# Four transformer layers on 8 cores: how the query and key parts of heads 0 and 1 reach the stacks, and the order of the work around them

## The chip, the cores and the metric

The kernel runs on all 8 cores of one Trainium2 chip. Each core has a matrix engine (TensorE, PE in the profile), VectorE (DVE), ScalarE (ACT), GpSimd (POOL) and SyncE (SP), which here only issues transfers, and 16 DMA engines that move them. The engines run on their own and wait for each other through semaphores. The metric is the device time of the slowest core in microseconds (us).

## The reference

The input x has 2 batches of 1024 tokens of 288 values. Four layers follow each other, each with its own weights, with 16 heads of 18 values and a hidden width of 1152:

```python
ada = silu(c) @ W_ada + b_ada                       # 6 x 288 values per batch
shift1, scale1, gate1, shift2, scale2, gate2 = split(ada, 6)
h = layernorm(x) * (1 + scale1) + shift1
q, k, v = heads(h @ W_qkv + b_qkv)                  # 16 heads of 18
attn = softmax(q @ k.T / sqrt(18))
x = x + gate1 * ((attn @ v) @ W_proj + b_proj)
h = layernorm(x) * (1 + scale2) + shift2
x = x + gate2 * (gelu(h @ W_fc1 + b_fc1) @ W_fc2 + b_fc2)
```

In layers 1, 2 and 4 of the text (`l` = 0, 1, 3 in the code) attention runs over the 1024 tokens of a batch. In layer 3 (`l` = 2, CROSS) it runs over the 16 heads of a token.

## The kernel before, in words

Four cores share a batch. Each computes layers 1 to 3 for all 1024 tokens and layer 4 for its own 256. Tokens lie on partitions in 8 tiles of 128; activations are transposed by TensorE, and float32 products are made of a high and a low part.

**Parts and stacks.** The 576 query and key columns of a layer are computed in 5 chunks of rows (`CHUNKS`, the last has 64 rows), each of up to 1024 tokens. Each chunk is cut into three bfloat16 parts: ScalarE writes the high part (`first_part`, L942), VectorE the remainder (L1231), ScalarE the second part (L949), VectorE the third (L1236). SyncE stores the high part twice and the other two once into `parts_scratch` in DRAM (L620, L622), and loads from there into two stacks, `q_stack` (`q_last` in layer 4) and `k_stack` (L602). A stack has, for a head, 54 rows of the large products, 10 rows of masks and negated maxima, and from row 64 on 54 rows of the small products; for odd heads large and small are exchanged. The stacks are loaded by groups of heads: in layers 1 and 2 heads 0 to 1, 2 to 5, 6 to 9, 10 to 13, 14 to 15, in layer 4 four groups of four. The rows of masks come as broadcasts from `rows_scratch` (L584, L585). There are four buffers for parts (`SLOTS`), so chunk 4 (`e` = 4) takes the buffer of chunk 0 when its stores have landed. These buffers lie over the probabilities and other tiles, so ScalarE waits for every store before its small activation (L970) and the exponentials behind it (L989).

**Attention.** A pass covers two heads (four in layer 4; in layers 1 and 2 the first pass is cut into two halves of the tokens). For a pass TensorE computes scores from the 54 large rows alone (L1617) and VectorE takes their maxima (L1251). The maxima of a pass are transposed (L1624), cut into two parts on VectorE (L1261, L1263: `neg_parts`, "split") and sent by SyncE into the query stack (L646). Only then come the scores proper over all 118 rows (L1648), the exponentials (L989) and the weighted values (L1662). The list `AUX` orders this auxiliary work: the maxima of the first pass, its split and a few maxima of the second pass ("spare": 2, in layer 4 four) stand ahead of the first scores, the rest is spread over the turns of the passes. Value tiles (the product with the value weights, 8 per layer, copied by ScalarE at L954) stand around the first maxima; `keep_awake` issues small matmuls on the identity, so that the clock of TensorE doesn't fall. GpSimd loads and splits the other weights of a layer from the point on where the last store of chunk 3 has landed.

**Order.** Every engine's order is written out by hand. SyncE's queue is one list: for each chunk its high store, a wait for its third part, its low store; behind chunk 0 (in layer 4 behind chunk 1) the loads of the first group; then, per pass, a wait for the split, the negated maxima, and the next group.

## Time and profile before

| | us |
|---|---|
| median of 3 runs (lowest, highest) | 1107.48 (1107.09, 1109.64) |
| the profiled execution | 1104.92 |
| its span on the slowest core | 1103.1 |
| spans of the 8 cores | 1090.2 to 1103.1 |
| busy: PE, DVE, ACT, POOL | 959.7, 667.0, 510.5, 207.8 |

All durations come from the profiled execution, whose span is from the first to the last instruction on its slowest core. A busy TensorE isn't a TensorE at its peak; its clock has two levels, 1.2 and 2.4 GHz, and the profile shows the level as a share of the full one. An engine's idle time costs only where it stands on the chain that ended last.

### The profile page before, as it was taken

What the parts mean: (1) busy time and instruction counts of PE and PEld (TensorE: products, weight loads), DVE (VectorE), ACT (ScalarE), POOL (GpSimd) and SP (SyncE); (2) the same over time, 40 slices, a digit from 0 to 9 for tenths busy, and PEclk for the clock granted to TensorE, in tenths of its full rate; (3) what the DMA queues carried; (4) which work ended last, traced back from release to release, by engine and by line L of the source; (5) the groups of instructions that cost most, each with busy time, mean ns of one, the idle gap of its engine ahead of it and who ended that gap; (6) DMA issues with size and microseconds to landing.
All of it is one profiled execution on the core that took longest, in us unless ns stands there. A gap on an engine that the chain in (4) does not pass through costs nothing.

```text
span 1103.1 us, 15467 instructions; the slowest of 8 cores (1090.2 to 1103.1 us)
## 1 busy us (share of the span) xinstructions
PE 959.7 (87%) x6210; PEld 556.4 (50%) x6210; DVE 667.0 (60%) x1090; ACT 510.5 (46%) x906; POOL 207.8 (19%) x211
## 2 busy tenths in 40 slices
PE   1768999999879997999999989995689989984987
PEld 1553222222368874222222267884578778872346
DVE  4556888887293766788888365561512373755823
ACT  1423476777722542457777844511122233440763
POOL 2006710000020002660000000003592000003740
PEclk9978999999999998999999999997555699995998
DMA  7264510000230046621000054019420400035400
GB/s 159 62 201 137 148 66 1 1 1 1 55 117 1 1 81 193 178 93 34 1 2 1 1 135 55 1 36 185 91 77 1 118 34 1 1 94 168 129 17 11
DMA packets 33883, 74.20 MB, mean 67 GB/s; under 512 B 5587, under 2 KB 9887, under 8 KB 33812
## 3 DMA queue, kind: packets, MB, share of 16 engines
q1 hardware_dynamic: 28020, 56.01, 18.9%
q0 software_dynamic: 5792, 17.21, 6.9%
q8 instruction: 49, 0.80, 0.3%
q14 instruction: 22, 0.18, 0.1%
HBM read 56.74 MB, written 16.31 MB: 66 GB/s over the span
## 4 chain that ended last, share of the span: by engine, by line
PE 69%; DVE 14%; DMA 9%; SPq 3%; ACT 3%; issue 2%; POOL 1%; DVEq 0%; POOLq 0%; ACTq 0%
PE ps L1405 13%; PE ps L1662 12%; PE ps L1648 12%; PE ps L1617 8%; DVE maxima L1251 5%; PE ps L1530 3%; PE ps L1758 3%; PE ps L1760 3%; PE ps L1759 3%; DMA k_stack<-parts_scratch 2%; PE ps L1391 2%; PE ps L1378 2%; DMA parts_scratch<-parts 2%; PE ps L1544 1%; DMA c_v<-heads_scratch 1%
## 5 line engine op out<-in xcount | busy, mean ns | idle before, releaser
L1251 DVE TENSOR_REDUCE maxima<-ps 128x2 f32<-128x1024 f32 x288 | 340.3, 1221 | 89.2 <-PE ps L1617 89.0
L989 ACT ACTIVATE prob<-ps 128x512 f32<-128x512 f32 x576 | 308.5, 601 | 153.4 <-PE ps L1648 151.8
L1662 PE MATMUL ps<-prob,V 128*32 128x512 f32 (+1 forms) x1280 | 173.5, 562 | 0.7 <-ACT prob L989 0.4
L1648 PE MATMUL ps<-q_stack,k_stack 118*128 118x512 bf16 x512 | 162.5, 386 | 6.5 <-ACT prob L989 4.5
L1648 PEld LDWEIGHTS ps<-q_stack,k_stack 118*128 118x128 bf16 x512 | 38.5, 97 | 179.3 <-ACT prob L989 127.3
L1617 PE MATMUL ps<-k_stack,q_stack 54*128 54x512 bf16 x592 | 107.9, 390 | 12.0 <-DMA k_stack<-parts_scratch 8.1
L1008 ACT ACTIVATE hid<-ps 128x512 f32<-128x512 f32 (+1 forms) x63 | 35.7, 567 | 88.9 <-PE ps L1405 77.1
L1758 PE MATMUL ps<-w_hi,hid_hi 128*128 128x288 f32 x234 | 71.3, 305 | 0.0
L1760 PE MATMUL ps<-w_lo,hid_hi 128*128 128x288 f32 x234 | 69.0, 295 | 0.0
L1759 PE MATMUL ps<-w_hi,hid_lo 128*128 128x288 f32 x234 | 69.0, 295 | 0.0
L1617 PEld LDWEIGHTS ps<-k_stack,q_stack 54*128 54x128 bf16 x592 | 24.5, 93 | 86.0 <-issue 59.4
L1314 DVE TENSOR_TENSOR hid_lo<-hid,hid_hi 128x512 fp32r<-128x512 f32 (+1 forms) x63 | 40.8, 652 | 35.0 <-ACT hid_hi L1013 34.9
L1405 PE MATMUL ps<-hT_hi,w_hi 128*128 128x512 f32 (+1 forms) x126 | 50.4, 400 | 13.0 <-ACT hid L1008 7.8
L1205 DVE TENSOR_TENSOR x<-x,ps 128x288 f32<-128x288 f32 x50 | 22.0, 452 | 54.9 <-PE ps L1761 47.2
L1391 PE MATMUL ps<-ident,H 128*128 128x128 f32 (+1 forms) x228 | 34.2, 310 | 23.9 <-DVE H L1113 23.9
L880 ACT CAST hT_hi<-ps 128x512 fp32r<-128x512 f32 (+1 forms) x40 | 21.0, 566 | 72.5 <-PE ps L1391 72.4
L1662 PEld LDWEIGHTS ps<-prob,V 128*32 128x32 f32 x1280 | 27.3, 108 | 45.3 <-issue 25.4
L1405 PE MATMUL ps<-hT_lo,w_hi 128*128 128x512 f32 (+1 forms) x126 | 48.9, 388 | 0.0
L707 POOL TENSOR_SCALAR mods<-mods 128x576 f32<-128x576 f32 x2 | 3.3, 1658 | 241.4 <-DMA mods<-mods_scratch 241.4
L1405 PE MATMUL ps<-hT_hi,w_lo 128*128 128x512 f32 (+1 forms) x126 | 48.8, 387 | 0.0
L780 POOL DMA_DIRECT2D raw<-w_proj x3 | 2.6, 859 | 237.7 <-DMA parts_scratch<-parts 237.7
L685 POOL TENSOR_TENSOR w_lo<-raw,w_hi 128x768 fp32r<-128x768 f32 (+1 forms) x24 | 45.9, 1912 | 2.0
(177 smaller groups left out, 1645.8 us busy)
## 6 DMA issues: line engine op xcount, KB each, us to landing
k_stack<-parts_scratch SPq DMA_DIRECT2D x48, 216.0 KB
q_stack<-parts_scratch SPq DMA_DIRECT2D x32, 216.0 KB
ada_tile<-ada_w SPq DMA_DIRECT2D x3, 1944.0 KB
raw<-w_fc POOLq DMA_DIRECT2D x12, 432.0 KB, 4.1
parts_scratch<-parts SPq DMA_DIRECT2D x16, 288.0 KB
raw<-w_fc POOLq DMA_DIRECT2D x12, 384.0 KB, 5.3
raw<-w_qkv SPq DMA_DIRECT2D x8, 432.0 KB, 12.5
heads_scratch<-stage SPq DMA_DIRECT2D x6, 504.0 KB
```

Of the source, the lines that this page charges most:

```text
L685: nc.gpsimd.tensor_tensor(lo, src, hi.bitcast(F32), ALU.subtract).then_inc(pool_chain, 1)
L989: nc.scalar.activation(prob[:, turn % 2, k], ps[:, u % 3], ACT.Exp, scale=ATTN_SCALE).then_inc(exp_done, 1)
L1251: nc.vector.reduce_max(dst, ps[:, bank:bank + 2], AX_X).then_inc(aux_free, 1)
L1314: nc.vector.tensor_tensor(hid_lo[:, i % FC, 0:width], hid[:, i % 2, 0:width], hid_hi[:, i % FC, 0:width].bitcast(F32), ALU.subtract).then_ ...
L1391: ins = nc.tensor.transpose(dst, src, ident[:])
L1405: ins = nc.tensor.matmul(dst, s, m, start=(n == 0), stop=(n == len(stationary) - 1))
L1617: ins = nc.tensor.matmul(ps[:, bank + j], q_of(l, r, h0 + j, slice(t * P, (t + 1) * P)), k_stack[r, h0 + j, half * HALF:(half + 1) * HALF] ...
L1648: ins = nc.tensor.matmul(ps[:, u % 3, j * width:(j + 1) * width], k_stack[0:SROWS, head, kc * P:(kc + 1) * P], q_of(l, slice(0, SROWS), he ...
L1662: ins = nc.tensor.matmul(ps[TILE_HEADS * j:TILE_HEADS * (j + 1), 7, 0:width], V[:, kc, head * VW:head * VW + TILE_HEADS], prob[:, turn % 2 ...
L1758: nc.tensor.matmul(bank, hid_hi[:, c, cols], w2_hi[:, c], start=(c == 0), stop=False)
L1759: nc.tensor.matmul(bank, hid_lo[:, c, cols], w2_hi[:, c], start=False, stop=False)
L1760: nc.tensor.matmul(bank, hid_hi[:, c, cols], w2_lo[:, c], start=False, stop=False)
```

## The change

It has seven parts.

- Layers 1, 2 and 4: the large rows of heads 0 and 1 (in layer 4 heads 0 to 3) are copied from the parts buffers straight into the stacks (`direct`), the high part when it is there, the second when it is there. From `parts_scratch` come only their small rows. The maxima of the first pass wait for `direct_loaded` instead of the group's load.
- SyncE: the first group is loaded behind chunk 2's stores. In layers 1 and 2 then come chunk 3's high store, the second group, chunk 4's high store, the negated maxima of pass 0 (in layer 1 the broadcast of the modulation ahead of them), the low stores of chunks 3 and 4, and the third group. In layer 4 all stores come first, then the second group, then the negated maxima.
- The negated maxima's high part is sent before the wait for the low part.
- TensorE: the first maxima product stands ahead of the last half of chunk 4, the other maxima and the value tiles alternate one by one behind it; one run of `keep_awake` matmuls (nine) between the value tiles is gone. Bank numbers change with it.
- VectorE: one maximum ahead of the remainder of chunk 4; the third parts of chunks 3 and 4 behind the first split (in layer 4 behind the second maximum).
- The start: VectorE's weight remainders wait for each copy of ScalarE alone, and ScalarE's bias copy of layer 1 stands behind the first high parts.
- Layer 1: the mask rows are stored in DRAM ahead of the second piece of the modulation, and the mask rows' broadcasts wait for the modulation's copy.

Core of the diff:

```diff
@@ sync engine @@
+                def direct(e, part):
+                    m = CHUNKS[l][e]
+                    for (which, r0, heads, h0), _, _ in chunk_pieces(l, m):
+                        if h0:
+                            continue
+                        stack, cols = (k_stack if which else queries), columns_of(l, which)
+                        for head in range(STAGE_HEADS[l]):
+                            row = r0 - m * P + head
+                            first = LOW * (head % 2)
+                            src = parts[e % SLOTS][row:row + (HD - 1) * heads + 1:heads, part:part + 1, 0:cols]
+                            if which:
+                                if part == 0:
+                                    sp.dma_start(stack[first + 2 * HD:first + TERMS, head, 0:cols], src[:, 0]).then_inc(direct_loaded, 16)
+                                row = first + 1 - part
+                                sp.dma_start(stack[row:row + 2 * HD - 1:2, head, 0:cols], src[:, 0]).then_inc(direct_loaded, 16)
+                            elif part == 0:
+                                sp.dma_start(stack[first:first + 2 * HD, head, 0:cols], src.broadcast_to([HD, 2, cols])).then_inc(direct_loaded, 16)
+                            else:
+                                sp.dma_start(stack[first + 2 * HD:first + TERMS, head, 0:cols], src[:, 0]).then_inc(direct_loaded, 16)
...
+                for e in range(3):
+                    store_high(e)
+                    store_low(e)
+                wait_stored(range(FIRST_CHUNKS[l]))
+                load_group_rows(0)
+                if l == LAST:
...
+                else:
+                    store_high(3)
+                    wait_stored([1])
+                    load_group_rows(1)
+                    store_high(4)
+                    if l == 0:
+                        load_mods(0, 1)
+                    load_neg(0)
+                    store_low(3)
+                    store_low(4)
+                wait_stored(range(1, NM))
+                load_group_rows(2)
@@ scalar engine @@
                     if e >= SLOTS:
 
                         act.wait_ge(stored[e % SLOTS], stores(l, e % SLOTS, e - SLOTS + 1))
+                        act.wait_ge(direct_loaded, 16 * before("direct", l + 1))
...
             high_parts(0, 0, 0, HALF)
+            split_bias(0)
@@ vector engine @@
-                dve.wait_ge(wq_chain, 7 * l + 3)
+                dve.wait_ge(wq_high, 3 * l + 1)
                 rows = slice(2 * REST, XROWS)
                 nc.vector.tensor_tensor(wq_x[rows], raw_x[rows], wq_x[rows].bitcast(F32), ALU.subtract).then_inc(wq_chain, 1)
                 for i in range(2):
+                    dve.wait_ge(wq_high, 3 * l + 2 + i)
...
+                    for e in range(1, 4):
+                        second_rest(e)
+                        third_part(e - 1)
                     for n, item in enumerate(AUX[l]):
+                        if n == 1:
+                            second_rest(4)
+                        if n == (2 if l == LAST else AUX[l].index(("split", 0)) + 1):
+                            third_part(3)
+                            third_part(4)
@@ tensor engine @@
                     for n in range(1 + wide[NM - 1]):
+                        if n == wide[NM - 1]:
+                            first_maximum()
                         chunk(NM - 1, n)
...
-                            if i == 0:
+                            if p == 0 and i == 0:
+                                pe.wait_ge(direct_loaded, 16 * before("direct", l + 1))
+                            if s > 0 and i == 0:
...
-                    for t in range(ahead):
-                        if t == 3:
-
-                            keep_awake(3, 9)
-                        value_tile(t)
-                    for i, item in enumerate(first):
+                    queries_and_keys(lambda: auxiliary(first[0]))
+                    for i, item in enumerate(first[1:]):
                         auxiliary(item)
-                        if i + ahead < TT:
-                            value_tile(i + ahead)
+                        if i < TT:
+                            value_tile(i)
```

SyncE at the start of layer 2, before (`parts_57` is the buffer of chunks 0 and 4, `parts_58` of chunk 1, `parts_102` of 2, `parts_103` of 3; a row gives line, tiles and rows x elements):

```order
L584 DMA q_stack<-rows_scratch 10x16x1024 [waits fc2_ready,mods_ready]
L585 DMA k_stack<-rows_scratch 10x16x1024
L620 DMA parts_scratch<-parts_57 36x2x1024 [waits part1_done]
L620 DMA parts_scratch<-parts_57 36x2x1024
L620 DMA parts_scratch<-parts_57 56x2x1024
L622 DMA parts_scratch<-parts_57 36x2x1024 [waits parts_done]
L622 DMA parts_scratch<-parts_57 36x2x1024
L622 DMA parts_scratch<-parts_57 56x2x1024
L602 DMA q_stack<-parts_scratch 54x2x1024 [waits stored2,stored3,stored1,stored0]
L602 DMA q_stack<-parts_scratch 54x2x1024
L602 DMA k_stack<-parts_scratch 54x2x1024 x2
```

and now:

```order
L604 DMA q_stack<-rows_scratch 10x16x1024 [waits fc2_ready,mods_ready]
L605 DMA k_stack<-rows_scratch 10x16x1024
L649 DMA q_stack<-parts_57 36x1x1024 [waits part1_done]
L649 DMA q_stack<-parts_57 36x1x1024
L645 DMA k_stack<-parts_57 18x1024
L647 DMA k_stack<-parts_57 18x1024
L645 DMA k_stack<-parts_57 18x1024
L647 DMA k_stack<-parts_57 18x1024
L667 DMA parts_scratch<-parts_57 36x2x1024 x2
L667 DMA parts_scratch<-parts_57 56x2x1024
L651 DMA q_stack<-parts_57 18x1024 [waits part2_done]
L651 DMA q_stack<-parts_57 18x1024
```

The direct copies stand ahead of chunk 0's stores, and the loads of heads 0 and 1 are gone from this place.

SyncE further on in layer 2, before, around the negated maxima (`neg_parts`):

```order
L622 DMA parts_scratch<-parts_103 48x2x1024 [waits parts_done]
L622 DMA parts_scratch<-parts_103 72x2x1024
L622 DMA parts_scratch<-parts_103 8x2x1024
L620 DMA parts_scratch<-parts_57 28x2x1024 [waits part1_done]
L620 DMA parts_scratch<-parts_57 36x2x1024
L622 DMA parts_scratch<-parts_57 28x2x1024 [waits parts_done]
L622 DMA parts_scratch<-parts_57 36x2x1024
L646 DMA q_stack<-neg_parts 1x4x128 [waits stored3,stored2,aux_free,stored1,stored0]
L646 DMA q_stack<-neg_parts 1x4x128 x3
L602 DMA q_stack<-parts_scratch 54x2x1024 x4
L602 DMA k_stack<-parts_scratch 54x2x1024 x4
```

and now:

```order
L630 DMA q_stack<-parts_scratch 54x2x1024 [waits stored1]
L630 DMA q_stack<-parts_scratch 54x2x1024 x3
L630 DMA k_stack<-parts_scratch 54x2x1024 x4
L667 DMA parts_scratch<-parts_57 28x2x1024 [waits part1_done]
L667 DMA parts_scratch<-parts_57 36x2x1024
L700 DMA q_stack<-neg_parts 1x4x128 [waits neg_high_done]
L700 DMA q_stack<-neg_parts 1x4x128
L700 DMA q_stack<-neg_parts 1x4x128 [waits aux_free]
L700 DMA q_stack<-neg_parts 1x4x128
L664 DMA parts_scratch<-parts_103 48x2x1024 [waits parts_done]
L664 DMA parts_scratch<-parts_103 72x2x1024
L664 DMA parts_scratch<-parts_103 8x2x1024
```

The loads of heads 2 to 5 have moved ahead of the negated maxima, and the low stores of chunks 3 and 4 behind them.

VectorE in layer 1, before, from the remainder of chunk 3 to the first split (`rest_59`, `rest_106` hold remainders):

```order
L1231 TENSOR_TENSOR rest_106<-ps,parts_103 128x1024 [waits parts_done,part1_done]
L1236 TENSOR_TENSOR parts_102<-rest_59,parts_102 128x1024 [waits rest_done,part2_done]
L1231 TENSOR_TENSOR rest_59<-ps,parts_57 64x1024 [waits parts_done,part1_done]
L1236 TENSOR_TENSOR parts_103<-rest_106,parts_103 128x1024 [waits rest_done,part2_done]
L1236 TENSOR_TENSOR parts_57<-rest_59,parts_57 64x1024 [waits rest_done,part2_done]
L1251 TENSOR_REDUCE maxima<-ps 128x2 [waits aux_ready,parts_done]
L1251 TENSOR_REDUCE maxima<-ps 128x2 [waits aux_ready] x7
L1254 TENSOR_REDUCE neg_max<-maxima 128x8 [waits aux_free]
L1261 CAST neg_parts<-ps 8x128 [waits aux_ready]
L1263 TENSOR_TENSOR neg_parts<-ps,neg_parts 8x128 [waits dve_chain]
```

and now:

```order
L1318 TENSOR_TENSOR rest_106<-ps,parts_103 128x1024 [waits parts_done,part1_done]
L1325 TENSOR_TENSOR parts_102<-rest_59,parts_102 128x1024 [waits rest_done,part2_done]
L1347 TENSOR_REDUCE maxima<-ps 128x2 [waits aux_ready]
L1318 TENSOR_TENSOR rest_59<-ps,parts_57 64x1024 [waits parts_done,part1_done]
L1347 TENSOR_REDUCE maxima<-ps 128x2 [waits aux_ready] x7
L1350 TENSOR_REDUCE neg_max<-maxima 128x8 [waits aux_free]
L1357 CAST neg_parts<-ps 8x128 [waits aux_ready]
L1359 TENSOR_TENSOR neg_parts<-ps,neg_parts 8x128 [waits neg_high_done]
L1325 TENSOR_TENSOR parts_103<-rest_106,parts_103 128x1024 [waits rest_done,part2_done]
L1325 TENSOR_TENSOR parts_57<-rest_59,parts_57 64x1024 [waits rest_done,part2_done]
```

One maximum has moved ahead of chunk 4's remainder, and the third parts of chunks 3 and 4 behind the split.

## Rows read from the trace of the kernel before

**Rows 1.** The page: the whole chain that ended last, by engine.

```profile
PE 69%; DVE 14%; DMA 9%; SPq 3%; ACT 3%; issue 2%; POOL 1%; DVEq 0%; POOLq 0%; ACTq 0%
```

**Rows 2.** The chain of layer 1: start us, us, what.

```profile
25.57 0.92 ACT wq_hi L857
...
26.52 1.05 DVE wq_x L1121
...
27.60 2.03 DVE wq_lo L1123 x2
...
31.69 7.05 PE ps L1405 x21
...
40.83 1.64 DMA mods_scratch<-ada_rows
...
43.28 4.32 DMA masks_scratch<-mask_block
...
47.67 1.02 ACT parts L942
...
53.11 9.09 DMA parts_scratch<-parts
...
85.93 4.56 PE ps L1378 x20
...
101.39 1.79 PE ps L1378 x16
...
105.81 4.02 DMA q_stack<-neg_parts
```

**Rows 3.** The chain of layer 2.

```profile
411.14 6.13 DMA k_stack<-parts_scratch
...
438.25 11.35 DMA k_stack<-parts_scratch
```

**Rows 4.** ScalarE in layer 1: start us, us, instruction, [idle before it, what ended that].

```profile
82.65 0.20 ACT L970 ACTIVATE c_exp<-cT 96x3 f32<-96x3 f32 x1 [3.28 <-DMA parts_scratch<-parts]
...
90.83 2.22 ACT L989 ACTIVATE prob<-ps 128x512 f32<-128x512 f32 x4 [7.98 <-PE ps L1648]
```

**Rows 5.** SyncE's transfer issues in layer 2.

```profile
400.82 1.48 SPq L620 DMA_DIRECT2D parts_scratch<-parts  x3
...
410.05 0.65 SPq L602 DMA_DIRECT2D q_stack<-parts_scratch  x2
...
414.10 4.71 SPq L620 DMA_DIRECT2D parts_scratch<-parts  x3
...
431.15 3.29 SPq L646 DMA_DIRECT2D q_stack<-neg_parts  x4
```

**Rows 6.** ScalarE in layer 2.

```profile
430.27 0.20 ACT L970 ACTIVATE c_exp<-cT 96x3 f32<-96x3 f32 x1 [0.34 <-DMA parts_scratch<-parts]
...
436.12 2.22 ACT L989 ACTIVATE prob<-ps 128x512 f32<-128x512 f32 x4 [5.65 <-PE ps L1648]
```

**Rows 7.** Stretches of layer 2: length, busy by engine, clock, DMA share, GB/s.

```profile
389.00:398.00 9.00, 8.57 (x42) 6.53 (x42) 6.77 (x22) 1.55 (x3) 0.00 (x0) 1.00 0.59 69
...
412.00:428.00 16.00, 10.31 (x58) 7.11 (x56) 10.51 (x10) 3.88 (x10) 0.00 (x0) 0.89 0.83 255
...
448.00:452.00 4.00, 2.85 (x19) 0.79 (x17) 2.18 (x4) 0.60 (x1) 3.40 (x4) 1.00 0.38 83
```

**Rows 8.** TensorE in layer 1: the product that completes chunk 0.

```profile
43.64 0.50 PE L1405 MATMUL ps<-hT_hi,wq_hi 128*128 128x512 f32 x1 [0.22 <-DVE hT_x L1136]
```

**Rows 9.** VectorE in layer 2: its first maximum.

```profile
417.90 1.23 DVE L1251 TENSOR_REDUCE maxima<-ps 128x2 f32<-128x1024 f32 x1 [3.21 <-PE ps L1617]
```

**Rows 10.** The chain of layer 4.

```profile
998.77 2.51 DMA parts_scratch<-parts
...
1004.54 6.96 DMA q_last<-parts_scratch
...
1015.30 4.19 PE ps L1378 x20
```

More of the change, by code:

```diff
@@ L232 @@
     "neg": [sum(neg_row_loads(l, p) for p in range(len(PASSES[l]))) for l in range(L)],
+    "direct": [0 if l == CROSS else DIRECT[l] for l in range(L)],
     "output": [0 if l == CROSS else STAGES[l] for l in range(L)],
@@ L636, in _, with load_group_rows @@
-                for slot in range(SLOTS):
-                    sp.wait_ge(stored[slot], stores(l, slot))
-                for p, (s, _, t0, t1) in enumerate(PASSES[l]):
-                    sp.wait_ge(aux_free, before("aux", l) + AUX[l].index(("split", p)) + 1)
-                    n, heads = t1 - t0, STAGE_HEADS[l]
-                    at_once = heads if n == TILES[l] else 1
-                    for h in range(0, heads, at_once):
-                        for j in range(2):
+                def load_group_rows(g):
+                    for block in ROW_BLOCKS[l]:
+                        which, _, heads, h0 = block
+                        if load_group(l, block) != g:
+                            continue
+                        stack = k_stack if which else queries
+                        for head in range(0, heads, 2):
+                            for first, small in ((0, 0), (LOW, 1)):
+                                dst, rows = stack[first:first + TERMS, h0 + head:h0 + head + 2], product_rows(block, small, head)
+                                if g == 0:
+                                    left = 1 - small
+                                    dst, rows = dst[:, left:left + 1], rows[:, left:left + 1]
+                                sp.dma_start(dst, rows).then_inc(stack_loaded[g], 16)
@@ new lines, in wait_stored, with load_neg @@
+                def wait_stored(es):
+                    for e in es:
+                        sp.wait_ge(stored[e % SLOTS], stores(l, e % SLOTS, e + 1))
+                def load_neg(p):
+                    s, _, t0, t1 = PASSES[l][p]
+                    n, heads = t1 - t0, STAGE_HEADS[l]
+                    sp.wait_ge(neg_high_done, before("pass", l) + p + 1)
+                    for j in range(2):
+                        if j == 1:
+                            sp.wait_ge(aux_free, before("aux", l) + AUX[l].index(("split", p)) + 1)
+                        at_once = heads if n == TILES[l] else 1
+                        for h in range(0, heads, at_once):
@@ L1424, in chunk @@
                     if e == NM - 1 and n == 0:
-                        pe.wait_ge(rest_done, before("parts", l) + 1)
+                        pe.wait_ge(rest_done, before("parts", l) + 2)
                     c = min(cols, HALF)
```

149 lines of the change are left out of this document (78 added, 71 removed).

## The prediction

> **What bounds the kernel now.** I read the chain of waits first. TensorE holds 69% of it, DMA 9% [rows 1]; in the attention proper the chain alternates between score matmuls, weighted values and maxima, and nothing there is changed. So the question is what lies between the query/key product and the first exponential of layers 1, 2 and 4. The chain of layer 1 shows it [rows 2]: ScalarE copies the last weights at 25.57, VectorE's remainders end at 29.6, TensorE starts at 31.69; ScalarE's first query/key part starts only at 47.67, held by the mask rows' store (43.28 + 4.32); the parts' store takes 9.09 us, the load of heads 0 and 1 follows (6.13 in layer 2, [rows 3]), then eight maxima, and twenty waking matmuls (4.56) end near 90.5. The first exponential is at 90.83 [rows 4]. Layer 2 is the same without the mask wait: first store issued at 400.82, loads issued at 410.05, negated maxima issued at 431.15 [rows 5], first exponential at 436.12 [rows 6].
>
> Two more views matter. ScalarE waits for the last store of parts before its exponentials: its small activation at 82.65 and at 430.27 is released by that DMA [rows 4, 6] (the probabilities lie over the parts buffers). And the transfers: from 412 to 428 they move 255 GB/s at a share of 0.83 [rows 7]. The queue was full there, so what stands ahead of a transfer in bytes counts, not only when it is issued.
>
> **The start of layer 1.** The remainder of the small weight tile (1.05) and the first of the two big ones (1.02) no longer wait for ScalarE's last weight copy; the bias copy (about 0.9) goes behind the activations' high parts. VectorE then ends the second big remainder at 26.5 + 1.0 = 27.5 instead of 29.6, and TensorE starts 2.0 earlier, at 29.7 [rows 2]. Everything to the first query/key part moves by these 2.0. The wait for the mask rows goes too (they are stored before the modulation), so ScalarE starts that part when its product is there: seven matmuls begin at 43.64 [rows 8], 1.8 for them, less 2.0 = 43.5, against 47.67. The mask broadcasts into the stacks are issued at about 40.8 + 0.6 - 2.0 = 39.4 instead of 47.6. They are 0.655 MB, and in layer 2 such a pair moves at 69 GB/s [rows 7]: 9.5 us, done at 49.0. That is the number that counts: behind it the queue is free.
>
> **What has to pass before the first exponential.** In KB by the shapes: direct copies 432; stores of chunks 0 to 2, 3072; the other halves of heads 0 and 1, 432; high part of chunk 3, 512; heads 2 to 5, 1728; high part of chunk 4, 256; the maxima, small; then the low parts of chunks 3 and 4, 768, for which ScalarE waits. Sum 7200 KB = 7.37 MB, in layer 1 plus the modulation broadcast 0.59 = 7.96 MB. Before, stores and one group were 5472 KB = 5.60 MB. So heads 0 and 1 come earlier, but 1.77 MB of heads 2 to 5 now stand ahead of the maxima and of the last stores.
>
> The price of these bytes is bounded from two sides. If wide and narrow transfers overlap, all go at 255 GB/s [rows 7]. If not: the load of heads 0 and 1 alone, 0.885 MB from 410.05 to 411.14 + 6.13 = 417.3, less a landing of 1.64 as the small store at 40.83 has it, is 158 GB/s [rows 2, 3, 5]; then 2.21 MB of loads and direct stack rows take 14.0, the rest goes at 255. I take the middle, because loads and stores follow each other closely there.
>
> - Layer 2: 400.8 + 7.37/0.255 (28.9) + 1.6 = 431.3, or 400.8 + 14.0 + 20.2 + 1.6 = 436.6; middle 434.0 against 436.1: gain 2.1.
> - Layer 1: 49.0 + 31.2 + 1.6 = 81.8, or 49.0 + 14.0 + 22.5 + 1.6 = 87.1; middle 84.5 against 90.8: gain 6.3.
>
> Is another step later? SP has 50 issues at 0.33 to 0.49 us [rows 5]: 16 to 25 us, below the 29 to 36 of the bytes. The maxima: in layer 2 ten direct copies and three stores are issued in some 5.4 us from 400.8 and land 1.6 later, near 408; then VectorE takes one maximum and waits for the chunk 4 part, whose buffer is free when chunk 0's stores have landed; that was 410.05, when the loads behind them were issued [rows 5], and may be 412. From the first maximum at 417.90 [rows 9] to the negated maxima's issue at 431.15 it was 13.2, so they are ready by 427, and wait for the queue. Hence the early maxima gain nothing beyond the bytes. The value tiles between them, and the third parts of chunks 3 and 4 behind the split, stand in that cover; if it went, each third part would cost about the 1.2 of a maximum over as many elements [rows 9].
>
> What eats from it: TensorE now wakes (twenty matmuls) while it waits for the queue, and may be at the lower clock when scores begin. Sixteen such matmuls take 1.79 warm, twenty 4.56 at half clock [rows 2]; the first scores at half clock cost 0 to 3 us, I take 1.0, the nearer case since exponentials pace them. The second maxima are queued behind heads 6 to 9, which now start only after all stores; in layer 1 that landing was 4.02 and late [rows 2]: -0.5 to +3, taken +0.5. In layer 2 the wait for heads 2 to 5 (438.25 + 11.35, [rows 3]) goes: TensorE was busy 2.85 of the 4 us around it [rows 7]; -1.0.
>
> Net: layer 1 -6.3 + 1.0 + 0.5 = -4.8; layer 2 -2.1 + 1.0 + 0.5 - 1.0 = -1.6.
>
> **Layer 4.** The stores all stand ahead of heads 4 to 7 there, as now, and the bytes are the same. The first eight maxima start earlier, but what ends last is the load of heads 4 to 7 (2.51, then 6.96), four maxima and the cold waking matmuls 4.19 [rows 10]. Twenty narrow issues are new; about 14 more issues in all precede that load, at 0.39 some 5.5 us of SP time, against the wait of 2.5 and the load's own queueing that shrink with it. From -4.5 (the load 2 earlier, the matmuls at full clock, 1.8 instead of 4.2) to +3; I take -1.0, nearest to the unchanged landing. Layer 3 is untouched, and the weights GpSimd prepares are first needed behind all passes.
>
> **Sum.** -4.8 - 1.6 - 1.0 = -7.4. The profiled execution took 1104.92, its span 1103.1; so 1097.5, and the median shown is 2.6 above it: 1100.
>
> **Rivals.**
> - *More overlap* (1089). All bytes at 255 GB/s or better, clock warm: layers 1 and 2 give 9.0 and 5.8, layer 4 some 4. For it: stores and loads already run at share 0.83. Against: a lone group took 158.
> - *No change* (1106.5). Of the gains only the start's 2.0 remain, less 1.0 of slow clock: the direct copies are hidden by the queue anyway, so the change doesn't shorten what it aims at. For it: the maxima aren't what ends last in my sum.
> - *Slower: maxima and last stores stuck behind heads 2 to 5* (1116). If the group's landing is all transfer, its rate is 0.885/7.2 = 123 GB/s: 2.21 MB take 18.0, the rest at 230 takes 22.4 and 25.0. First exponentials at 442.8 (+6.7) and 93.6 (+2.8); with the second maxima and clock, less what layer 4 and heads 2 to 5 give, near +9. It decides from an effective rate under some 205 GB/s: 7.37 and 7.96 MB in the 33.7 and 40.2 us there are. My middle amounts to 233.
>
> A rule speaks for this rival. The Trainium skill ("DMA: Bandwidth & Descriptors", "Why a DMA increments its semaphore by 16 and not by 1") says a transfer uses the largest number of engines up to 16 that divides its outer size: 54 rows and 18 rows then get 9, always the lowest. By it the busiest engine carries an estimated 96 KB of the load of heads 0 and 1 and 656 KB of all, and at the rate of that load an estimate for layer 2's first exponential is 441. The 158 GB/s of the lone group against 255 of the mixture agree with it; no row shows the engines singly.
>
> **How the numbers follow.** Forecast 0.52 (its own range 1093 to 1105), more overlap 0.17, no change 0.15, slower 0.16. The range 1089 to 1111 holds the forecast, most of the overlap case, no change, and the near part of the slower one. About 0.3% (3.3 us) is what a measurement can tell here: faster by more 0.69, within 0.15, slower 0.16.
>
> **What would show it.** TensorE's first product at 29.7; first query/key part at 43.5; mask broadcasts issued near 39.4; in layer 2 a first maximum near 410 (417.9 before) but the first exponential near 434, released by the last stores of parts, not by the maxima. The forecast is wrong if the span between first store and first exponential of layer 2 differs from 33 by over 3 us, or if layer 4's first exponential moves by more than 4.

## The result, and the profile after

The changed kernel takes 1125.53 us (median of 4 runs, 1122.98 to 1128.40) against 1108.56 for the kernel before, timed beside it. The ratio is 1.0138, 95% interval 1.0095 to 1.0181: 1.4% slower. The forecast was 1100 us with a range of 1089 to 1111, so both the size and the sign were wrong, and the result lies outside the range. Where a median and a ratio below seem to disagree, go by the ratio: some medians hold executions in which a die was disturbed, and the ratio leaves those out.

The page of the profiled execution (1128.4 us, slowest core 3) differs from [rows 1] first of all in the share of SyncE's queue, "SPq". The span line and the chain by engine:

```profile
span 1125.6 us, 15392 instructions; the slowest of 8 cores (1113.0 to 1125.6 us)
...
PE 68%; DVE 12%; SPq 8%; DMA 6%; ACT 3%; issue 3%; POOL 0%; DVEq 0%; ACTq 0%; POOLq 0%
```

SPq went from 3% to 8% of the chain, and DMA from 9% to 6%. SPq is time in which the chain runs through SyncE's own issuing of transfers, not through a transfer. That is where most of the answer lies; the rest of this section shows where it sits. I read core 6, the core of the rows ahead of the prediction (its span was 1103.1 and is 1120.1).

The chain of layer 2 on core 6 after (start us, us, what), which answers [rows 3]:

```profile
408.21 0.96 ACT parts L1034
...
409.22 0.73 SPq L651
...
414.00 0.39 SPq L667
...
418.05 1.74 SPq L667
...
423.05 1.03 SPq L630
...
434.80 7.36 DMA parts_scratch<-parts
442.24 1.28 ACT L1055
...
443.74 0.49 ACT prob L1074
```

From 409.22 to 434.80 every piece of the chain is a SyncE issue: 25.6 us. L651 is a direct copy, L667 and L664 are stores of parts, L630 is a load of a group. No landing of heads 0 and 1 and no maximum is in the chain; of their loads it holds only four issues (422.52 to 424.81). SyncE's issues themselves, which answer [rows 5] (start, total us, instruction, count):

```profile
402.75 1.70 SPq L649 DMA_DIRECT2D q_stack<-parts  x2
404.50 0.73 SPq L645 DMA_DIRECT2D k_stack<-parts  x1
...
407.51 1.67 SPq L667 DMA_DIRECT2D parts_scratch<-parts  x3
409.22 1.51 SPq L651 DMA_DIRECT2D q_stack<-parts  x2
...
417.64 2.59 SPq L667 DMA_DIRECT2D parts_scratch<-parts  x3
...
426.11 2.76 SPq L630 DMA_DIRECT2D q_stack<-parts_scratch  x4
...
431.28 2.54 SPq L700 DMA_DIRECT2D q_stack<-neg_parts  x4
433.87 2.70 SPq L664 DMA_DIRECT2D parts_scratch<-parts  x5
```

These rows have no gap between them in the full view. From 402.75 to 436.57 SyncE issues 54 transfers (10 direct, 28 stores, 4 + 8 loads, 4 of negated maxima): 33.8 us, 0.63 us each. A direct copy is the dearest of the common kinds: over all cores its issue takes at least 0.70 us, and 0.70 to 0.83 in the median, by line and stack; a group's load takes 0.27 at least. On average the transfers do not fill the queue in that time. The stretch from first part to last issue after, and then from first part to first exponential before (length, busy by engine, clock, DMA share, GB/s):

```profile
401.70:436.60 34.90, 24.72 (x132) 16.86 (x131) 24.19 (x23) 12.79 (x18) 0.00 (x0) 0.90 0.58 178
```

```profile
399.80:436.10 36.30, 28.40 (x153) 21.46 (x151) 24.41 (x23) 14.04 (x20) 3.88 (x5) 0.86 0.58 167
```

The forecast had counted on 255 GB/s throughout [rows 7]. ScalarE's end of it, which answers [rows 6]:

```profile
442.24 1.28 ACT L1055 ACT_TABLE_LOAD   x1 [11.69 <-DMA parts_scratch<-parts]
443.54 0.20 ACT L1055 ACTIVATE c_exp<-cT 96x3 f32<-96x3 f32 x1
443.65 2.03 ACT L1074 ACTIVATE prob<-ps 128x512 f32<-128x512 f32 x4
```

ScalarE is idle for 11.69 us until the last store of parts has landed. Then come its table load (1.28), which stands ahead of the small activation, and the exponentials. In the kernel before the table load was over 6 us ahead of the first exponential (436.12):

```profile
428.64 1.28 ACT L970 ACT_TABLE_LOAD   x1 [3.48 <-DMA parts_scratch<-parts]
```

The landing of the last stores is itself long: 7.36 us here, and in layer 1 (core 6):

```profile
78.88 9.84 DMA parts_scratch<-parts
```

So two things stand in a row, SyncE's issues and then a landing behind the loads of heads 2 to 5. Layer 4 is the worst place. Its chain on core 6, which answers [rows 10]:

```profile
982.88 1.02 ACT parts L1027
983.92 0.82 SPq L645
984.78 0.72 SPq L647
...
1003.22 0.47 SPq L664
...
1012.72 1.69 SPq L667
...
1021.22 7.63 DMA q_last<-parts_scratch
...
1032.65 3.84 PE ps L1474 x20
```

From 983.92 to 1021.22 all 37.3 us are SyncE issues. Up to the last issue for heads 4 to 7 there are 60 in 37.7 us; in the kernel before there were 38 in 27.3 us, its waits included. Then the load of heads 4 to 7 lands, its four maxima are taken, TensorE wakes, and the scores start at 1036.5 instead of 1019.5.

The table splits the span by stage. Every value is the median over the eight cores of one profiled execution, worked out from when ScalarE's first part, the first exponential and the last exponential of each layer start.

| run | ratio to before | start to first part | layer 1: part to exp. | layer 1: exp.s | layer 2: part to exp. | layer 2: exp.s | layer 4: part to exp. |
|---|---|---|---|---|---|---|---|
| before | 1 | 46.8 | 40.5 | 202.1 | 36.7 | 202.2 | 43.6 |
| after | 1.0138 | 41.9 | 46.4 | 203.0 | 42.2 | 202.4 | 53.9 |
| copies halved | 1.0439 | 42.1 | 52.2 | 202.6 | 49.9 | 202.2 | 69.3 |
| no direct copies | 1.0190 | 41.2 | 47.3 | 202.2 | 48.1 | 202.6 | 50.0 |
| heads 2 to 5 late | 1.0146 | 43.5 | 36.6 | 209.2 | 36.0 | 208.3 | 54.0 |
| start alone | 0.9920 | 41.0 | 38.0 | 201.0 | 37.3 | 202.8 | 43.7 |
| copies by GpSimd | 0.9941 | 43.0 | 38.4 | 202.4 | 37.9 | 202.7 | 43.1 |
| old order of groups | 0.9930 | 42.9 | 36.3 | 203.2 | 36.1 | 202.9 | 43.7 |
| low parts first | 0.9954 | 43.0 | 37.6 | 201.8 | 37.2 | 204.4 | 43.5 |
| contiguous source | one execution | 42.0 | 45.7 | 202.3 | 42.7 | 203.3 | 54.1 |
| TensorE order, layer 4 | 1.0179 | 42.6 | 44.6 | 202.3 | 42.5 | 203.4 | 53.4 |
| all mended | 0.9895 | 42.3 | 35.4 | 203.1 | 34.2 | 202.7 | 43.7 |
| mended, low parts spread | 0.9857 | 41.9 | 34.5 | 202.3 | 32.3 | 202.4 | 43.8 |

Before to after: the start gives 4.9, layer 1 takes 5.9, layer 2 5.5, layer 4 10.3. The stages not shown add 0.4 (1.7 more between layers 1 and 2, 1.3 less ahead of layer 4), the exponentials 1.1. The sum is some 18.3, and the median span went from 1098.6 to 1117.1.

### The profile page after: what moved, and what is told of

Same layout as the page of the kernel before. It is cut to its first block, busy times and chain, and to the rows that moved or that the text cites. A ratio compares the mean times of both kernels' runs of the same rounds, so it can differ in the third digit from the quotient of the medians.

```text
span 1125.6 us, 15392 instructions; the slowest of 8 cores (1113.0 to 1125.6 us)
## 1 busy us (share of the span) xinstructions
PE 956.7 (85%) x6156; PEld 545.6 (48%) x6156; DVE 664.9 (59%) x1090; ACT 510.6 (45%) x906; POOL 207.8 (18%) x211
## 3 DMA queue, kind: packets, MB, share of 16 engines
q1 hardware_dynamic: 28380, 56.01, 18.8%
## 4 chain that ended last, share of the span: by engine, by line
PE 68%; DVE 12%; SPq 8%; DMA 6%; ACT 3%; issue 3%; POOL 0%; DVEq 0%; ACTq 0%; POOLq 0%
PE ps L1762 13%; PE ps L1501 13%; PE ps L1748 12%; PE ps L1714 8%; DVE maxima L1347 4%; PE ps L1628 3%; PE ps L1853 3%; PE ps L1855 3%; PE ps L1854 3%; SPq L630 2%; PE ps L1487 2%; DMA c_q<-heads_scratch 2%; PE ps L1474 1%; SPq L667 1%; SPq L664 1%
## 5 line engine op out<-in xcount | busy, mean ns | idle before, releaser
L1748 PE MATMUL ps<-q_stack,k_stack 118*128 118x512 bf16 x512 | 165.0, 391 | 29.7 <-DMA q_stack<-neg_parts 22.8
L1762 PE MATMUL ps<-prob,V 128*32 128x512 f32 (+1 forms) x1280 | 176.1, 566 | 0.7 <-ACT prob L1074 0.4
L1853 PEld LDWEIGHTS ps<-w_hi,hid_hi 128*128 128x128 f32 x234 | 43.9, 188 | 2.8
```

The source lines that it names most:

```text
L1748: ins = nc.tensor.matmul(ps[:, u % 3, j * width:(j + 1) * width], k_stack[0:SROWS, head, kc * P:(kc + 1) * P], q_of(l, slice(0, SROWS), he ...
L1762: ins = nc.tensor.matmul(ps[TILE_HEADS * j:TILE_HEADS * (j + 1), 7, 0:width], V[:, kc, head * VW:head * VW + TILE_HEADS], prob[:, turn % 2 ...
L1853: nc.tensor.matmul(bank, hid_hi[:, c, cols], w2_hi[:, c], start=(c == 0), stop=False)
```

## The experiments

Two theories were left by the profile. The issue theory: SyncE's time to issue, above all for the direct copies, ends last. The queue theory, my rival ahead of the result: the bytes of heads 2 to 5 ahead of the last stores end last. A third is TensorE's order in layer 4.

### Twice the issues, the same bytes

```diff
- for head in range(STAGE_HEADS[l]):
+ for head, c0 in [(h, c) for h in range(STAGE_HEADS[l]) for c in (0, cols // 2)]:
...
- src = parts[e % SLOTS][row:..., part:part + 1, 0:cols]
+ src = parts[e % SLOTS][row:..., part:part + 1, c0:c0 + cols // 2]
```

> The changed kernel with each direct copy issued in two halves of its columns: the same bytes and rows, twice the issues (20 instead of 10 in layers 1 and 2, 40 instead of 20 in layer 4). Issue theory (SyncE's own issuing, 0.70 to 0.77 us for a direct copy, is what ends last): first part to first exponential grows by 10 x 0.74 = 7 us in layers 1 and 2 (46.7 and 42.2 before it) and by 15 us in layer 4 (54.3), so some 1125 + 29 = 1154 us. Queue theory (the bytes of heads 2 to 5 ahead of the last stores end last): the bytes are the same, so 1125 within 3 us. If an issue's price goes with its bytes, the halves cost 0.37 us each and the time stays too; the durations of the issues in the trace then tell it.

Measured: ratio 1.0439 (1.0388 to 1.0490), which on 1108 us is 1157. Layer 1 grew by 5.8, layer 2 by 7.7, layer 4 by 15.4 (7, 7 and 15 expected). The issue of half a copy costs what a whole one did (layer 2, core 6; 18 rows each, of 1 KB instead of 2):

```profile
408.72 0.73 SPq L646 DMA_DIRECT2D k_stack<-parts  x1
...
410.25 0.70 SPq L646 DMA_DIRECT2D k_stack<-parts  x1
```

So the price of an issue doesn't go with its bytes, and the issues are on the path. The queue theory expected no change and falls as the whole cause.

### The copies issued by GpSimd

```diff
+ def direct_copies(l):
+     for e in range(FIRST_CHUNKS[l]):
+         pool.wait_ge(part1_done, before("parts", l) + e + 1)
+         direct(l, e, 0)        # pool.dma_start in place of sp.dma_start
+         pool.wait_ge(part2_done, before("parts", l) + e + 1)
+         direct(l, e, 1)
```

> The changed kernel with its direct copies issued by GpSimd, which is idle there, instead of SyncE: the same copies and bytes, the order of all else on SyncE kept, 10 issues fewer on SyncE in layers 1 and 2 and 20 in layer 4. Issue theory: SyncE is the line of work that ends last, so first part to first exponential shrinks by the 7.4 us of those issues in layers 1 and 2 where nothing else then ends last (46.4 and 42.2 to 39 and 35, no lower than the 33 that the split at 27.4 plus late stores and landing give) and by up to 15 in layer 4 (53.9 to 42 to 46, TensorE's interleaved value tiles hold it above 40): some 1125 - 24 = 1101 us. Theory that the copies' transfers themselves (narrow, 18 or 36 rows) clog the queue: nothing changes, 1125. GpSimd's own issuing could be slow (over 1.5 us each); then the first maxima are late and the time is 1125 or more.

Measured: ratio 0.9941 (0.9904 to 0.9977). The copies and the order of all else are those of the changed kernel; what differs is the engine that issues the copies, and with it when they and the stores start. 1.9% are back (0.9941 / 1.0138 = 0.981, some 22 us). GpSimd's issues of layer 2 on core 6:

```profile
389.38 1.28 POOL L807 DMA_DIRECT2D q_stack<-parts  x2 [77.74 <-ACT parts L1034]
390.62 0.59 POOL L803 DMA_DIRECT2D k_stack<-parts  x1
```

By line and stack they take 0.54 to 0.67 us in the median where SyncE took 0.70 to 0.83, on an engine that had been idle for 77.74 us. Layer 1 gains 8.0 (7.4 expected), layer 4 10.8, as expected. Layer 2 gains only 4.3 where 7.4 were expected: from its first issue to its last store SyncE needs 32.0 us instead of 35.9 (medians). On core 6 it now stands idle for 2.56 us, waiting for the third part of chunk 0 (390.21 to 392.77), and some issues are long:

```profile
410.29 3.17 SPq L630 DMA_DIRECT2D k_stack<-parts_scratch  x4
```

This is 0.79 us for each of four loads that take 0.27 at least. The last store's landing is still 5.84 us in the chain. So the issues are not the whole cause in this layer.

The trace bears on a rule of the Trainium skill ("DMA: Bandwidth & Descriptors", "Issuing engines are not separate DMA queues"): transfers started by several engines share the same DMA engines, so starting them elsewhere saves only the sequencer's time, "which is usually small relative to the DMA itself". What this run saved is in the main time to issue; that the transfers share engines, no run shows singly. "Usually small" doesn't hold here: 40 copies at 0.74 are some 30 us of issuing in three layers, and the run is 22 us faster without them on SyncE.

### Without direct copies

```diff
- direct(e, 0)
...
- dst, rows = dst[:, left:left + 1], rows[:, left:left + 1]
```

> The changed kernel without its direct copies: heads 0 and 1 (0 to 3 in layer 4) come whole from DRAM, the order of everything else is kept. Issue theory: SyncE gets 7.5 us back in layers 1 and 2 and 15 in layer 4, but the first maxima wait for the load again; first part to first exponential 38 to 41 us in layers 1 and 2 (46.7 and 42.2 with the copies) and 44 to 46 in layer 4 (54.3); some 1125 - 5 - 2 - 9 = 1109 us. Queue theory: 0.43 MB less of copies and 0.43 MB more of loads leave the queue as full, and the last stores stand behind heads 2 to 5 as before: layers 1 and 2 unchanged or later by what the maxima lose, 1123 us or more.

Measured: ratio 1.0190 (1.0157 to 1.0223): no better than the change. Layer 4 fell by 3.9, but layer 2 grew by 5.9. VectorE on core 6 in layer 2:

```profile
426.88 1.23 DVE L1337 TENSOR_REDUCE maxima<-ps 128x2 f32<-128x1024 f32 x1 [14.28 <-PE ps L1702]
```

The first maximum comes 24.5 us behind the first part (12.6 with the copies, 17.9 in the kernel before), because the load of heads 0 and 1 now stands behind the stores of three chunks, and what follows the maxima (the split, the last third parts, their stores) moves with it. My expectation of 38 to 41 had left that chain out. Both theories missed here. What stays: in the new order the copies, issues on SyncE included, are a net gain of 0.9 us in layer 1 and 5.9 in layer 2, and a net loss of 3.9 in layer 4.

### Heads 2 to 5 behind the last stores

```diff
  store_high(3)
- wait_stored([1])
- load_group_rows(1)
  store_high(4)
...
  store_low(3)
  store_low(4)
+ wait_stored([1])
+ load_group_rows(1)
  wait_stored(range(1, NM))
  load_group_rows(2)
```

> The changed kernel with the load of heads 2 to 5 in layers 1 and 2 issued behind the negated maxima and the last stores, as the kernel before had it; direct copies kept. Queue theory: 1.77 MB, 7 us at 251 GB/s, no longer stand ahead of the last stores, so both layers start their exponentials 7 us or more earlier (first part to first exponential 35 in layer 2) and the time is 1110 or less. Issue theory: eight issues, 4.3 us of SyncE, go behind; the last stores are issued 4 us earlier, but VectorE's third parts behind the maxima (27 us after the first part) and their landing hold them: 38 us in layer 2, 1117 us. Layer 4 is unchanged under both (54.3).

Measured: ratio 1.0146 (1.0106 to 1.0186), unchanged. The first exponentials came 9.8 us earlier in layer 1 and 6.2 in layer 2, more than the issue theory's 4.3: for the first exponentials the queue theory was nearer (7 or more, 35 us in layer 2; measured 36.0, where the issue theory had 38). Eight issues and 1.77 MB left the way, and the landing of the last stores in layer 2 fell from 7.36 to 3.36 us:

```profile
423.30 3.36 DMA parts_scratch<-parts
```

But the stage of exponentials grew by 6.2 and 5.9, so both theories' times missed. SyncE and the chain, layer 2, core 6:

```profile
424.88 2.09 SPq L630 DMA_DIRECT2D q_stack<-parts_scratch  x4
427.02 2.49 SPq L630 DMA_DIRECT2D k_stack<-parts_scratch  x4
429.69 2.94 SPq L630 DMA_DIRECT2D q_stack<-parts_scratch  x4
432.67 4.94 SPq L630 DMA_DIRECT2D k_stack<-parts_scratch  x4
```

```profile
443.98 6.40 DMA q_stack<-neg_parts
```

Two groups, heads 2 to 5 and 6 to 9, now stand in a row ahead of the second negated maxima. The landing of these negated maxima took 6.40 us. A gain at one wait was given back at the next.

### The order of the groups of the kernel before

In layers 1 and 2 each group stands behind its own negated maxima again; layer 4 is the kernel before's.

```diff
+ load_neg(0)
+ store_low(3)
+ store_low(4)
+ wait_stored(range(1, NM))
+ load_group_rows(1)
  for p in range(1, len(PASSES[l])):
      load_neg(p)
-     load_group_rows(p + 2)
+     load_group_rows(p + 1)
```

> Direct copies, early maxima and the new start kept in layers 1 and 2, but each later group of heads is loaded behind the negated maxima it has in the kernel before (heads 2 to 5 behind the first, heads 6 to 9 behind the second); layer 4 as before the change. If the two loads in a row were what lengthened the exponentials' stage in the run with heads 2 to 5 late (209.2 and 208.3 against 202.6 us), that stage is back at 202.5 in both layers while the first exponentials keep their 36.6 and 36.0 us behind the first part, and layer 4 is at 43.7: 1107.5 - 4.9 (start) - 3.9 (layer 1, from 40.5) - 0.7 (layer 2) = 1098 us. If instead the late group itself lengthens it, the stages stay at 208 and the time is 1109.

Measured: ratio 0.9930 (0.9887 to 0.9972), 1100 us on 1108. The stages of exponentials are back at 203.2 and 202.9, the first exponentials stay at 36.3 and 36.1. So the two loads in a row had cost the 6 us, and the early load of heads 2 to 5 costs 6 to 10 us where SyncE issues the copies too. (Where GpSimd issues them it costs 3.0 and 3.7: 38.4 and 37.9 against 35.4 and 34.2 in the run with all mended.)

### The start alone

The kernel before, with only the new start: VectorE's `wq_high` waits, the bias copy later, the mask rows stored ahead of the modulation.

```diff
- dve.wait_ge(wq_chain, 7 * l + 3)
+ dve.wait_ge(wq_high, 3 * l + 1)
...
+ store_mods(0, 1)          # behind the mask rows
```

> The kernel before with the changed start of layer 1 alone (VectorE waits for the first weight copy only, the bias copy later, mask rows stored ahead of the modulation, whose broadcast goes ahead of the negated maxima). Start theory: the first query/key part comes 4.9 us earlier as in the changed kernel (41.9 against 46.8), nothing behind it is other than before, so 1107.5 - 4.9 = 1102.6 us. Rival: the mask broadcasts (0.66 MB) and the stores still queue behind one another, so that the first exponential gains only the 2.0 us of TensorE's earlier start: 1105.5 us.

Measured: ratio 0.9920 (0.9879 to 0.9961), 1099 us. The first part comes 5.8 us earlier and the first exponential another 2.5. It was expected at 4.9 in all. This part alone makes the kernel faster; what the rest of the change costs on top of it is 2.2% (1.0138 / 0.9920), some 24 us. The edit also moves the mask rows' broadcasts and the modulation's; how much each of its parts gives wasn't separated.

### Low parts ahead of the maxima

```diff
+ third_part(3)
  for n, item in enumerate(AUX[l]):
...
+     if n == 2: third_part(4)
```

> As the run with the old order of groups, but VectorE takes the third parts of the last two chunks ahead of the maxima and SyncE stores them ahead of the negated maxima (layers 1 and 2). If the last stores' landing behind the split is what opens the exponentials, they come 1.5 to 2 us earlier in both layers (34.5 us behind the first part), 1095 us; if the negated maxima are then last, whose issue SyncE reaches later by five stores (2.5 us), nothing is won: 1098 to 1100.

Measured: ratio 0.9954 (0.9913 to 0.9995), not better than 0.9930, and the first exponentials later by 1.3 and 1.1 where 1.5 to 2 earlier was hoped for. VectorE, layer 2, core 6:

```profile
404.11 1.23 DVE L1333 TENSOR_TENSOR parts<-rest,parts 128x1024 bf16<-128x1024 f32 x1 [7.17 <-ACT parts L1042]
405.25 1.22 DVE L1360 TENSOR_REDUCE maxima<-ps 128x2 f32<-128x1024 f32 x1
```

The third part of chunk 3 waits 7.17 us for ScalarE, whose second part of chunk 3 stands behind the first part of chunk 4, and the first maximum is queued behind it: 18.8 us behind the first part instead of 12.5.

### A contiguous source

```diff
- src = parts[e % SLOTS][row:row + (HD - 1) * heads + 1:heads, part:part + 1, 0:cols]
+ src = parts[e % SLOTS][row:row + HD, part:part + 1, 0:cols]
```

> The changed kernel with the 18 source rows of each direct copy taken from neighbouring partitions instead of every second or fourth one (the copies then carry other heads' rows, so the output's values differ). If an issue costs 0.70 to 0.77 us because its source steps over partitions, it falls to the 0.3 to 0.45 of the loads and the time falls by some 10 us; if it costs that because both ends lie in SBUF, the durations stay at 0.70 and the time at 1125.

A single execution took 1134.6 us, with 45.7, 42.7 and 54.1 us from part to exponential in layers 1, 2 and 4, as in the changed kernel (46.4, 42.2, 53.9). The issues stayed at 0.70 at the least and 0.70 to 0.85 in the median. Stepping over partitions isn't what makes them dear. Nor do two ends in SBUF alone: the negated maxima go from SBUF to SBUF too and take SyncE 0.50 at the least, 0.57 in the median in layers 1 and 2. What does make them dear stays open.

### TensorE's order in layer 4

```diff
+ if l == LAST:
+     queries_and_keys(lambda: None)
+     for t in range(TT):
+         value_tile(t)
+     for item in first:
+         auxiliary(item)
```

> The changed kernel, all its issues on SyncE kept, but in layer 4 TensorE takes the last chunk's product and all eight value tiles ahead of the first maximum, and VectorE the last remainders and third parts too, as in the kernel before. Issue theory: SyncE issues without a gap from the first part on, so the order of TensorE and VectorE changes nothing: first part to first exponential in layer 4 stays at 53.9 us (52 to 55), 1125 us. TensorE-order theory (the product held behind the first maximum, and maxima at 1.45 us beside value tiles, are what layer 4 lost): it falls by 5 or more, to 48 or less, 1119 us.

Measured: layer 4 at 53.4 us, as the issue theory has it (53.9 before, 48 or less for the other). The ratio is 1.0179 (1.0143 to 1.0216), which overlaps the changed kernel's. The chain there, core 6, is still SyncE's:

```profile
983.06 0.82 SPq L645
...
997.88 0.47 SPq L667
```

### All mended, and the best version

The first has the copies on GpSimd, the old order of groups, and in layer 4 the last chunk's product and the value tiles ahead of the maxima. The second also spreads VectorE's last third parts and stores them ahead of the negated maxima.

```diff
+ if n in (3, 4) and l < LAST:
+     third_part(n)
...
- load_neg(0)
  store_low(3)
  store_low(4)
+ load_neg(0)
```

> Direct copies by GpSimd in layers 1, 2 and 4, each later group of heads behind the negated maxima as in the kernel before, and in layer 4 the last chunk's product and the value tiles ahead of the maxima. If the issues on SyncE and the order of the groups are the two costs of the change: first part to first exponential 34 us in layers 1 and 2 (36.3 and 36.1 with the copies on SyncE), stages at 202.5, layer 4 at 38 (43.1 with the last chunk held back): 1093 us, ratio 0.985. If layer 4 is held by the landing of heads 4 to 7 and that does not come earlier, it stays at 43 and the time is 1098.

> As the run with all three mended, but in layers 1 and 2 VectorE's last two third parts lie between the fourth and the fifth maximum instead of behind the split, and their stores go ahead of the negated maxima. If the last stores' landing still opens the exponentials, they come 1 to 2 us earlier in each layer (33 us behind the first part), 1091 us; if VectorE's maxima, 2 us later for it, are last, nothing is won, 1093 to 1095.

Measured: ratios 0.9895 (0.9864 to 0.9925) and 0.9857 (0.9829 to 0.9886), 1096 and 1092 us on 1108. Both beat both kernels; between the two, the ratios overlap, and only the stages of layers 1 and 2 (0.9 and 1.9 us) tell them apart. Layers 1 and 2 went as expected or better (35.4 and 34.2, then 34.5 and 32.3). Layer 4 stayed at 43.7 where 38 was expected. Its chain in the first of the two, core 5:

```profile
976.58 3.66 DMA q_last<-parts
...
980.34 0.37 ACT parts L1040
...
981.21 9.22 PE ps L1518 x49
...
990.80 9.15 DVE maxima L1364 x8
```

The chunk 4 part waits for the direct copies to land (its buffer is theirs), then come 9.22 us of product and value tiles, then eight maxima. I had named the landing of heads 4 to 7 as what might hold layer 4; it was this chain, on all eight cores. Ahead of its first piece it holds 10.3 us of GpSimd's own issues of the copies (966.32 to 976.58), so in layer 4 the sequencer that issues them is on the path again. In the second, the first exponentials of layer 2, core 6, no longer follow the last stores but the scores:

```profile
411.05 0.20 ACT L1068 ACTIVATE c_exp<-cT 96x3 f32<-96x3 f32 x1
413.91 2.22 ACT L1087 ACTIVATE prob<-ps 128x512 f32<-128x512 f32 x4 [2.65 <-PE ps L1764]
```

Set side by side, four runs show that in layers 1 and 2 the two costs are not independent. Issued by GpSimd instead of SyncE, the same copies save 8.0 and 4.3 us in the changed order of groups, but 0.9 and 1.9 in the old one (36.3 and 36.1 against 35.4 and 34.2). In layer 4 taking the copies' issues off SyncE gives the whole loss back (10.8 us for 10.3).

## Why the prediction was wrong, point by point

Three steps are read from the changed kernel on core 6: the chain of layer 1, SyncE's issue of the first mask broadcast, and VectorE in layer 2.

```profile
24.05 0.92 ACT wq_hi L938
...
28.12 6.70 PE ps L1501 x21
...
41.71 1.02 ACT parts L1027
```

```profile
37.59 0.41 SPq L604 DMA_DIRECT2D q_stack<-rows_scratch  x1
```

```profile
414.51 1.23 DVE L1347 TENSOR_REDUCE maxima<-ps 128x2 f32<-128x1024 f32 x1 [2.47 <-PE ps L1714]
...
429.54 0.28 DVE L1359 TENSOR_TENSOR neg_parts<-ps,neg_parts 8x128 bf16<-8x128 f32 x1
```

- **The step that failed** is "SP has 50 issues at 0.33 to 0.49 us: 16 to 25 us, below the 29 to 36 of the bytes", and its twin in layer 4 (below). Measured: 54 issues in 33.8 us. The durations were the means of the two cheapest rows of [rows 5]; its four rows together hold 12 issues in 10.13 us, 0.84 each, one row of three at 1.57. All of SyncE's issues of layer 2 before, from 400.82 to the last store, are 32 in 20.4 us, 0.64 each; times 50 that is 32 us, beside 29 to 36 of the bytes and not below. For the direct copies I took the price of another kind of transfer. The row nearest to them was L646, also from SBUF to SBUF, 0.82 each in [rows 5].
- **The landing of the last stores** was the second term that failed. I took 1.6 us for it, from a small store on an idle queue. After the last issue it took 5.6 (436.57 to 442.16), in layer 1 a piece of 9.84. With heads 2 to 5 moved behind the stores the same piece of layer 2's chain fell from 7.36 to 3.36 us. The sum took the larger of issues and bytes; in fact the last stores were issued at the end and then still stood behind 1.77 MB issued shortly before.
- **The sum of layer 2, set right.** From SyncE's first issue to the first exponential I had 33.2 us; core 6 took 40.9. Of the 7.7 more, 2.2 are the issues (33.8 for 31.6 of bytes), 4.0 the landing, 1.5 ScalarE's table load and small activation, which I had put at nothing: before, they ended while ScalarE still waited for scores, and now nothing hides them.
- **The price of the bytes.** I had the queue at 255 GB/s for the whole stretch from [rows 7], which was its fullest. It moved 178, because for most of the stretch the transfers waited to be issued. There is also a slip in the working: "2.21 MB of loads and direct stack rows" leaves 0.44 MB of them out (432 + 432 + 1728 KB are 2.65 MB), which makes the later bound 1.1 us and the middle 0.6 us too early.
- **The start of layer 1** (rows above) was right in kind and too small: 2.0 us expected for TensorE's first product, which came on core 6 at 28.1 instead of 31.7; the last weight copy itself was 1.5 earlier. The first part came at 41.7 (43.5 forecast), the mask broadcasts were issued at 37.6 (39.4). The run with the start alone put the whole at 0.8%, 9 us with what follows in layer 1. The first exponential of layer 1 was forecast at 84.5 and came at 88.9: SyncE issued without a gap from 42.75 on, so the 49.0 at which I had the queue free held nothing back, and the issues and the long landing did.
- **The first maximum of layer 2** came at 414.5 against 410 forecast, 12.8 us behind the first part instead of 10.2: ten copies at some 0.75 instead of some 0.4.
- **Maxima that gain nothing, and last stores that release the exponentials**: right in kind. The negated maxima were ready near 429.8 (427 forecast), and it was the landing of the last stores that released ScalarE. But SyncE reached the negated maxima only at 431.28, and the last stores behind them.
- **The first exponential of layer 2** was at 443.7, not 434.0, and 41.9 us behind the first part, not 34.2. By the bound set ahead (33 us from first store to first exponential, 3 either way) the forecast falls: 36.1 on core 6, and the first store was itself issued 4.8 us later for six direct copies ahead of it.
- **The wait for heads 2 to 5** (-1.0) gave nothing: the exponentials took 203.0 and 202.4 us, as before. The clock (+1.0) and the second maxima (+0.5) don't stand out of the 1 us by which these stages differ between runs.
- **Layer 4** failed most: -1.0 forecast, +3 as its worst bound, +10.3 measured. The same step again: "about 14 more issues in all precede that load, at 0.39 some 5.5 us", part of it hidden. There were 22 more (60 against 38), of which the 20 copies took 0.70 to 1.0 each, some 15 us in all; the last issue for heads 4 to 7 came 10.4 us later, measured from SyncE's first, and the first exponential 10.3. With the copies on GpSimd the layer is back at 43.1.
- **The slower rival** had the sign and, for layer 2, nearly the size: 442.8 is 43.0 us behind the first part, measured 41.9. Its condition, an effective rate under some 205 GB/s, was met by the 178. The last stores did stand behind heads 2 to 5, which cost 6 to 10 us. What it lacked is why the rate was low, the issues, and with them layer 4; so its time of 1116 was 9.5 us short. In layers 1 and 2 the runs don't put one cause first: the late group gave 9.8 and 6.2 us, the copies on GpSimd 8.0 and 4.3, and the two overlap. The no-change rival's "copies hidden by the queue anyway" had the queue where the issues were.
- **The number of DMA engines.** By the rule of the Trainium skill ("DMA: Bandwidth & Descriptors", "Why a DMA increments its semaphore by 16 and not by 1") the estimate for layer 2's first exponential was 441, 41.2 us behind the first part. It came 41.9 behind. This doesn't bear the rule out: the chain holds 33.8 us of issues, 5.6 of landing and 1.5 of ScalarE instead, and with the copies issued by GpSimd core 6 had it 37.4 behind. No run shows the engines singly, so what part the rule has in the landings stays open.

## What to carry to other kernels

Count the issues of a queue as work of the engine that issues them, with the mean duration of that kind in that stretch and not the least one, and compare their sum with the time that the stretch has; an engine without a gap between its issues is a bound like any other. Don't take the larger of issues and bytes: what is issued last still has to land behind what was issued just ahead of it. A step that only starts something earlier is paid on whichever sequencer issues it, so put short extra transfers on an idle one, and count them there too. Moving a load ahead helps one wait and hurts the next: look at what is then queued in a row ahead of the following dependent transfer.

## What the runs showed of the hardware that I had not expected

- A direct copy from SBUF to SBUF takes SyncE 0.70 us at the least to issue with 18 rows, 2 KB or 1 KB a row, source rows contiguous or not; with 36 rows of 2 KB 0.78. A load from DRAM takes 0.27 at the least. GpSimd issued the same copies in 0.54 to 0.67 in the median.
- An issue of one form has no fixed price: the high store of 72 rows took 0.66 us at 414.43 and 1.74 at 418.05 in the changed kernel's layer 2, with the DMA engines busy at nearly the same share (0.79 and 0.80). What lengthens it isn't shown.
- The ten copies taken from SyncE in layer 2 were 7.3 us of issues, but its stretch from first issue to last store shrank by 3.9 (35.9 to 32.0), so a count of issues at a fixed price overstates what their removal gives.
- The landing of the same last stores took 3.36 or 7.36 us in layer 2, by whether eight loads of 216 KB had been issued ahead of them.
